# Memory attention: selection on GpSimd, the context as the moving operand, and the row sum in the matmul

### Which function is being tuned?

```python
qkv = x @ W_qkv.T
Q = qkv[..., :D]
scores = coef * jnp.einsum('bsd,bnd->bsn', Q, K_mem)          # K_mem = V_mem = ctx_2048
scores = scores - jnp.max(scores, axis=-1, keepdims=True)
thr = jax.lax.top_k(scores, clip_k)[0][..., -1:]               # clip_k = 54
scores = jnp.where(scores < thr, -jnp.inf, scores)
att = jax.nn.softmax(scores, axis=-1)
out = jnp.einsum('bsn,bnd->bsd', att, V_mem)
return out @ W_o.T                                             # added to x
```

### Which lines change?

GpSimd takes over the comparison with the cut (into a bf16 tile laid over `work`) and the product with the exponentials, in two instructions; VectorE only copies the cut. The context tile gets a 257th column of ones. The mix has the turned weights as the stationary operand and the context as the moving one, with rows of batch b as its result and the row sum as column 257; these rows are copied, turned by two transposes, copied again and then projected. In TensorE's turn the weights of b-1 are turned after the scores of b+1, not before; the turning of the mixed rows and the projection stand within the context's turns, ahead of groups 3 and 5. In ScalarE's turn the sum of the mask (`look`) stands behind the context's copies, and the copy of the scores ahead of the exponentials. A few semaphore increments of the weights' preparation are dropped.

```diff
-    eng.dma_start(tile[:, 0:RUN, :], ctx[b, 0:RUN * P, :].rearrange("(p j) d -> p j d", p=P)).then_inc(sem, 16)
+    eng.dma_start(tile[:, 0:RUN, 0:D], ctx[b, 0:RUN * P, :].rearrange("(p j) d -> p j d", p=P)).then_inc(sem, 16)
...
-    C = [g.sb(f"ctx{u}", [P, CHUNKS, D]) for u in range(CS)]
+    C = [g.sb(f"ctx{u}", [P, CHUNKS, D + 1]) for u in range(CS)]
...
+    cut = [g.sb(f"cut{u}", [S, 1]) for u in range(2)]
+    mixed = g.sb("mixed_rows", [S, D + 1])
+    kept = work[:].bitcast(BF16)[:, 0:L]
...
+            def weigh(b, u):
+                pool.wait_ge(chain, (b + 1) * LINKS)
+                stand_alone(pool, g.passed)
+                pool.wait_ge(att_ready, b + 1)
+                stand_alone(pool, g.passed)
+                pool.tensor_scalar(kept, sc[u][:], cut[u][:, 0:1], None, ALU.is_ge).then_inc(gated, 1)
+                pool.wait_ge(exp_done, b + 2)
+                pool.wait_ge(gated, b + CS + 1)
+                pool.tensor_tensor(att[:], kept, att[:], ALU.mult).then_inc(att_ready, 1)
...
+            with pool.Fori(1, PAIRS - 2) as i:
                 for u in range(2):
+                    b = i * 2 + u
+                    weigh(b, u)
+                    pool.wait_ge(s_full, b + 2)
+                    copy_queries(b + 3, 1 - u)
+                    residual(b - 2, u)
...
-            def short_rows(b):
+            def short_rows(b, last=False):
                 pe.wait_ge(short_ready, b + 1)
+                if not last:
+                    pe.wait_ge(sb_full, b + 2)
                 pe.matmul(short_sum, short[:], t["ones"][0:S, 0:1], start=True, stop=True).then_inc(short_full, 1)
...
-                    if finish is not None and n == 1:
+                    if finish is not None and n == 3:
+                        turn_mixed(finish)
+                    if finish is not None and n == 5:
                         project(finish)
...
             def mix(b, u):
-                pe.wait_ge(at_free, (b + 1) * AT + 2)
-                for k in range(KC):
-                    for j in range(CHUNKS):
-                        last = pe.matmul(ov[:, k * P:k * P + S], C[u][0:WIDTH[j], j, k * P:(k + 1) * P], attT[0:WIDTH[j], j, :],
-                                         start=(j == 0), stop=(j == CHUNKS - 1))
+                pe.wait_ge(at_free, (b + 1) * TURNS + 2)
+                for j in range(CHUNKS):
+                    last = pe.matmul(ov[0:S, 0:D + 1], attT[0:WIDTH[j], j, :], C[u][0:WIDTH[j], j, :],
+                                     start=(j == 0), stop=(j == CHUNKS - 1))
                 last.then_inc(pv_full, 1)
+            def turn_mixed(b):
+                pe.wait_ge(o_ready, b + 1)
+                pe.wait_ge(at_free, (b + 1) * TURNS + 1)
                 for k in range(KC):
+                    last = pe.transpose(at[0][:, k * S:(k + 1) * S], mixed[:, k * P:(k + 1) * P], t["ident"][0:S, 0:S])
+                last.then_inc(at_full, 1)
...
             def turn(b, i, u, first=False):
                 turn_context(b + 1, i + (u + 2) // CS, (u + 2) % CS, None if first else b - 2)
-                turn_weights(b - 1, u)
                 pe.wait_ge(sb_full, b + 1)
+                pe.wait_ge(chain, (b - 1) * LINKS + SEARCH + 3)
                 scores(b + 1, (u + 2) % CS)
+                turn_weights(b - 1)
                 mix(b - 1, u)
                 short_rows(b)
...
             def turn(b, i, u, again=True):
-                copy_context(b + 1)
-                if again is not None:
-                    copy_y(b - 2, u, again)
-                copy_weights(b - 1, 1 - u)
+                copy_context(b + 1, False, None if again is None else b - 2, u, again)
+                look(b, i, u)
+                copy_weights(b - 1)
+                copy_scores(b + 1, 1 - u)
                 exps(b, u)
-                copy_scores(b + 1, 1 - u)
                 copy_mix(b - 1)
-                look(b, i, u)
...
                 with dve.If(rows > 0):
+                    dve.wait_ge(att_ready, b + 1)
+                    stand_alone(dve, g.passed)
                     search(sc[u][:], work[:])
+                    keep_cut(u)
+                    ch.taken()
                 with dve.Else():
-                    dve.sem_inc(chain, SEARCH)
-                ch.n = n + SEARCH
-                dve.wait_ge(exp_done, b + 1)
-                dve.scalar_tensor_tensor(out=att[:], in0=sc[u][:], scalar=top[:, CLIP_K - 1:CLIP_K], in1=att[:],
-                                         op0=ALU.is_ge, op1=ALU.mult, accum_out=esum[u][:]).then_inc(att_ready, 1)
+                    dve.sem_inc(chain, SEARCH + 1)
+                ch.n = n + SEARCH + 1
```

More of the change, by code:

```diff
@@ L137, in prepare_weights @@
     copied, rows_in, dve_chain, act_done = g.sem("wt_copied"), g.sem("rows_in"), g.sem("prep_chain"), g.sem("prep_act")
-    pool_chain, own_rows = g.sem("prep_pool"), g.sem("row_copied")
+    pool_chain = g.sem("prep_pool")
     with nc.Block() as block:
@@ L221, in _ @@
                 act.wait_ge(row_done, i + 1)
-                act.activation(t[f"{n}_row"][:], steps_row[n][0:S, 0, :], ACT.Copy).then_inc(own_rows, 1)
+                act.activation(t[f"{n}_row"][:], steps_row[n][0:S, 0, :], ACT.Copy)
             act.wait_ge(gate_turned, 1)
-            act.activation(t["gT"][:], turned["wk"][:, 0, 0:KC * E].rearrange("p (k e) -> p k e", k=KC), ACT.Copy).then_inc(own_rows, 1)
-            act.activation(t["b1_all"][:], turned["wk"][:, 0, E * FC:2 * E * FC], ACT.Copy).then_inc(own_rows, 1)
+            act.activation(t["gT"][:], turned["wk"][:, 0, 0:KC * E].rearrange("p (k e) -> p k e", k=KC), ACT.Copy)
+            act.activation(t["b1_all"][:], turned["wk"][:, 0, E * FC:2 * E * FC], ACT.Copy)
         @block.tensor
@@ L373, in load_context @@
 def load_context(eng, tile, ctx, b, sem):
-    eng.dma_start(tile[:, 0:RUN, :], ctx[b, 0:RUN * P, :].rearrange("(p j) d -> p j d", p=P)).then_inc(sem, 16)
-    eng.dma_start(tile[0:REST, RUN, :], ctx[b, RUN * P:L, :]).then_inc(sem, 16)
+    eng.dma_start(tile[:, 0:RUN, 0:D], ctx[b, 0:RUN * P, :].rearrange("(p j) d -> p j d", p=P)).then_inc(sem, 16)
+    eng.dma_start(tile[0:REST, RUN, 0:D], ctx[b, RUN * P:L, :]).then_inc(sem, 16)
 def memory_attention(g, t, w, ct_dram):
@@ L401, in memory_attention @@
     nmax = g.sb("nmax", [S, 1])
-    esum = [g.sb(f"esum{u}", [S, 1]) for u in range(2)]
+    cut = [g.sb(f"cut{u}", [S, 1]) for u in range(2)]
+    mixed = g.sb("mixed_rows", [S, D + 1])
+    kept = work[:].bitcast(BF16)[:, 0:L]
     rinv = [g.sb(f"rinv{u}", [S, 1]) for u in range(2)]
@@ L410, in memory_attention @@
     ov = g.ps("ov", [P, BANK])
-    y = ov[0:S, D:2 * D]
-    short_sum = at[0][0:1, BANK - 1:BANK]
+    y = at[0][0:S, D:2 * D]
+    short_sum = sp_[0:1, len(BLOCKS) * BANK - 1:len(BLOCKS) * BANK]
     FIRST = B - GROUP
@@ L429, in memory_attention @@
     tr_full, tr_free = [g.sem(f"ctr_full{r}") for r in range(2)], [g.sem(f"ctr_free{r}") for r in range(2)]
-    chain, nmax_ready, exp_done, att_ready = g.sem("topk_chain"), g.sem("nmax_ready"), g.sem("exp_done"), g.sem("att_ready")
-    at_full, at_free, pv_full, oT_ready = g.sem("at_full"), g.sem("at_free"), g.sem("pv_full"), g.sem("oT_ready")
+    chain, nmax_ready, gated = g.sem("topk_chain"), g.sem("nmax_ready"), g.sem("scores_gated")
+    exp_done, att_ready = g.sem("exp_done"), g.sem("att_ready")
+    at_full, at_free, pv_full, o_ready = g.sem("at_full"), g.sem("at_free"), g.sem("pv_full"), g.sem("mixed_ready")
     y_full, y_done, added, rinv_done = g.sem("y_full"), g.sem("y_done"), g.sem("scaled_added"), g.sem("rinv_done")
@@ L440, in memory_attention @@
     AT = CHUNKS // 4
+    TURNS = AT + 1
+    SEARCH = 2 * ROUNDS - 1
+    LINKS = 1 + SEARCH + 1 + 1 + SEARCH + 1
     with nc.Block() as block:
@@ L480, in _, with copy_queries @@
         def _(pool):
-            def copy_queries(i, u):
-                pool.tensor_copy(qb[u][:], t["QT"][:, :, bass.ds((i * 2 + u) * S, S)]).then_inc(qb_full, 1)
+            def copy_queries(b, u):
+                pool.tensor_copy(qb[u][:], t["QT"][:, :, bass.ds(b * S, S)]).then_inc(qb_full, 1)
+            def weigh(b, u):
[7 more added lines that the diff above has]
+                pool.tensor_tensor(att[:], kept, att[:], ALU.mult).then_inc(att_ready, 1)
             def residual(b, u):
@@ L485, in residual @@
                 stand_alone(pool, g.passed)
-                pool.wait_ge(rinv_done, b + 1)
+                pool.wait_ge(rinv_done, b + 2)
                 stand_alone(pool, g.passed)
@@ L490, in residual @@
                 pool.tensor_tensor(t["X"][:, b, :], yb[u][:], t["X"][:, b, :], ALU.add).then_inc(added, 1)
+            for u in range(CS):
+                pool.memset(C[u][:, :, D:D + 1], 1.0).then_inc(gated, 1)
             for u in range(2):
[L493 to L497, removed]
-                for u in range(2):
-                    pool.wait_ge(s_full, i * 2 + u - 1)
-                    copy_queries(i, u)
-                    residual(i * 2 + u - 4, u)
```

(146 more changed lines are left out.)

### What did one profiled run look like?

The page is one execution under the profiler, slowest core; times in us unless marked ns, Lnnn a source line. Parts: engine busy times, 40 slices in busy tenths (PEclk is TensorE's granted clock), DMA queues, the critical chain, the costliest instruction groups (busy, mean ns, idle before and its releaser), DMA issues. The chain is left out here.

```text
span 3220.1 us, 78844 instructions
## 1 busy us (share of the span) xinstructions
PE 2917.4 (91%) x29424; PEld 1971.1 (61%) x29424; DVE 1978.0 (61%) x5707; ACT 1648.3 (51%) x2573; POOL 714.0 (22%) x818
## 2 busy tenths in 40 slices
PE   3699969988999995899999999999999999999967
PEld 2466646666666663466666666666666666666645
DVE  3477888882444445565656566665656666565758
ACT  2455535542243443455556565555556555555567
POOL 0010101110000002322323232232323233232227
PEclk6899989987999997999999999999999999999989
DMA  2555535532011012545354444535354453535321
GB/s 65 179 193 197 198 132 205 190 114 94 22 46 30 25 32 80 142 108 133 87 134 103 118 125 113 130 92 134 98 124 118 114 129 96 139 89 130 79 66 42
DMA packets 117024, 358.03 MB, mean 111 GB/s; under 512 B 12019, under 2 KB 43695, under 8 KB 108335
## 3 DMA queue, kind: packets, MB, share of 16 engines
q1 hardware_dynamic: 116782, 354.37, 39.2%
HBM read 143.82 MB, written 68.55 MB: 66 GB/s over the span
## 5 line engine op out<-in xcount | busy, mean ns | idle before, releaser
L1699 DVE TENSOR_REDUCE block_max<-front 100x1 f32<-100x512 f32 (+1 forms) x1536 | 961.2, 653 | 686.2 <-PE front L1469 682.2
L1627 ACT ACTIVATE probs<-hs 128x800 f32<-128x800 f32 (+1 forms) x768 | 619.9, 837 | 100.4 <-PE hs L1505 98.5
L1469 PE MATMUL front<-k_stack,hq_stack 96*100 96x512 bf16 (+1 forms) x1536 | 511.2, 377 | 20.4 <-DVE block_max L1699 13.9
L1676 POOL TENSOR_TENSOR k_rest<-k_rest,k_parts 128x512 f32<-128x512 f32 (+1 forms) x192 | 211.3, 1101 | 1174.2 <-ACT k_parts L1608 1173.3
L1505 PEld LDWEIGHTS hs<-hq_stack,k_stack 99*128 99x128 bf16 x6144 | 355.9, 98 | 104.8 <-ACT probs L1627 12.4
L1505 PE MATMUL hs<-hq_stack,k_stack 99*128 99x100 bf16 x6144 | 404.2, 207 | 3.3 <-ACT probs L1627 2.1
L1457 PE MATMUL front<-wvT,hctxT 128*128 128x256 f32 x1536 | 383.7, 393 | 3.8 <-ACT k_rest L1606 2.2
L1452 PE MATMUL front<-hctxT,wkT 128*128 128x512 f32 (+1 forms) x768 | 358.9, 591 | 20.2 <-DMA hctxT<-context_turned 16.1
L1612 ACT ACTIVATE values<-front 128x512 f32<-128x512 f32 x192 | 114.6, 597 | 462.8 <-PE front L1457 462.8
L1521 PE MATMUL hacc<-probs,values 128*17 128x100 f32 x12288 | 345.8, 251 | 6.1 <-ACT probs L1627 5.6
L1521 PEld LDWEIGHTS hacc<-probs,values 128*17 128x17 f32 x12288 | 247.1, 97 | 164.6 <-issue 136.3
(11 more groups left out here) (274 smaller groups left out, 3356.6 us busy)
## 6 DMA issues: line engine op xcount, KB each, us to landing
k_stack<-k_parts SPq DMA_DIRECT2D x384, 361.0 KB, 7.0
context_turned<-ctxT SPq DMA_DIRECT2D x32, 1444.0 KB, 6.9
hctxT<-context_turned SPq DMA_DIRECT2D x32, 1444.0 KB, 11.2
ctx<-in_ctx_dram SPq DMA_DIRECT2D x32, 1408.0 KB
mask<-in_mask_BxSxS_ff_dram SPq DMA_DIRECT2D x32, 564.1 KB
q_stacks<-q_stackT SPq DMA_DIRECT2D x32, 300.0 KB, 2.6
hq_stack<-q_stacks SPq DMA_DIRECT2D x64, 150.0 KB, 2.2
W<-in_L_ffn_w_dram SPq DMA_DIRECT2D x4, 1024.0 KB, 6.0
```

Source lines behind the costliest of these rows:

```text
L1469: last = pe.matmul(r[0:S, 0:m], QS[u][0:STACK, h, :], KS[u][0:STACK, h, c:c + m], start=True, stop=not masked)
L1627: act.activation(pr[v % PRS][0:WIDTH[j], :, :], sc[v % 2][0:WIDTH[j], :, 0:HQ * S], ACT.Exp).then_inc(e_done, 1)
L1676: pool.tensor_tensor(rest, rest, kparts[:, 0, k, c:c + z], ALU.subtract).then_inc(mid_done, 1)
L1699: dve.tensor_reduce(bmax[:, h, n:n + 1], r[0:S, 0:BLOCKS[n][1]], AX.X, ALU.max).then_inc(free[i % RING], 1)
```

### How long did it take before?

| | before |
|---|---|
| Time, median of 3 runs | 3216.75 us (3213.35 to 3217.31) |
| The profiled execution's own time | 3221.87 us |
| Its span in the trace | 3220.1 us |
| TensorE busy | 2917.4 us (91%) |
| VectorE busy | 1978.0 us (61%) |
| ScalarE busy | 1648.3 us (51%) |
| GpSimd busy | 714.0 us (22%) |
| Mean granted TensorE clock | 0.96 |
| An ordinary turn of memory attention, from the count of short rows at 501.73 us to the next at 519.66 us | 17.93 us |

### What was expected?

The prediction took TensorE's own order to bound each turn, at 18.3 us instead of 17.93. It summed 3217 + 10 for some 30 turns + 5 at the end = 3232 us, and predicted 3231, range 3194 to 3262.

### Did it help?

Slower: a run takes 0.77% more time than it did.

The changed kernel takes 3242.41 us (median of 4 runs, 3235.65 to 3244.96) where the kernel before, on the same chip, takes 3217.03. The ratio is 1.0077, with a 95% interval of 1.0063 to 1.0090: 25 us slower. A second time, on another occasion, it was 3240.55 against 3217.41, ratio 1.0074 (1.0057 to 1.0091).

What follows compares the result with a forecast made beforehand.

Steps and rivals of the forecast that it cites:

- VectorE stops being the limit: Ordinary turns of memory attention: VectorE loses the 1.72 us compare-and-multiply, so TensorE's 0.69 us wait for it goes.
- The uncovered copies cost 0.55 and 0.75 us: TensorE's turn: scores wait about 0.55 us for the last context copy, the mix 0.75 for the last weight copy.
- The mix falls by 0.8 us: Product with the context: 6.01 us become 5.2, as 24 passes of 257 columns at the scores' 0.84 ns a column.
- Turning the mixed rows, and two more copies, add 0.35 and 0.2 us: TensorE's turn: turning mixed rows adds about 0.35 us, ScalarE's two more copies within the context's turns about 0.2.
- GpSimd is barely in time: Each turn: GpSimd must deliver the weights about 10.4 us after the count; it starts at 1.5 and ends at 10.2.
- the 5.4 of the bound: GpSimd's comparison of 1,444 columns takes at most 5.4 us, reckoned from 0.96 us for 256 columns.
- The end costs 5 us: End of memory attention: 8.7 us replace 1.7 where nothing hides them, partly hidden, so 5 us more.
- 10 us forecast for turns: Ordinary turns: each grows from 17.93 to 18.3 us, 0.35 more for some 30 turns, 10 us.

### Why was the prediction right, and where its sum was wrong?

The change made the kernel 25 us slower (ratio 1.0077, interval 1.0063 to 1.0090), and the forecast was 3231 us, slower, with a range of 3194 to 3262. The main cause is TensorE's order: with the weights turned behind the scores, the last copy of the context and the last copy of the weights, both ScalarE's, run with TensorE waiting. Shown from both sides: that move alone, made in the kernel before, takes a turn from 17.93 to 18.71 us and the time to 3244.59; and the changed kernel with the weights turned ahead of the last block of the scores has turns of 17.25 instead of 18.13, and 3217.93 us, the time of before. The second run takes away only the wait ahead of the mix; the wait for the last context copy is shown by the first alone, where the trace names it (0.58 us).

Point by point:

- *VectorE stops being the limit.* Right. It had held the count back by 0.69 us in the turn of the table and by 0.57 on average over 19; afterwards it waits 1.2 to 1.7 us for the count itself. This gain was used up by the order before it could shorten anything.
- *The uncovered copies cost 0.55 and 0.75 us.* Right in mechanism, and nearly in size. The table gives one turn, from count to count, in the three orders; the move alone costs TensorE 0.75 ahead of the scores, 0.58 of it the wait for the last context copy, and 0.63 ahead of the mix.

| stretch of TensorE's turn, us | before | order moved alone | changed |
|---|---|---|---|
| count to the end of the context's turns and waits | 4.72 | 5.47 | 5.37 |
| scores | 4.85 | 4.90 | 4.89 |
| weights' turns and waits | 1.67 | 2.30 | 2.31 |
| mix | 6.00 | 6.04 | 5.56 |
| wait for VectorE | 0.69 | 0 | 0 |
| turn | 17.93 | 18.71 | 18.13 |

- *The mix falls by 0.8 us.* It fell by 0.44 to 0.48. The step that failed is the rate: a pass was costed at the scores' 0.84 ns a column, and 24 passes of 257 took 5.56 us, 0.90 ns a column. Without the 257th column it was 5.53, so the odd width isn't the reason; what is stays open.
- *Turning the mixed rows, and two more copies, add 0.35 and 0.2 us.* Mis-sized: the stretch with them is 5.37 us, and 5.47 without them in the moved order. TensorE waits for ScalarE's context copies there, and the two turns and the moved projection fill part of these gaps: between the context's groups it waits 0.49 us in the moved order and 0.25 here. The turn came out near the forecast (18.13 us for 18.3) in part by luck, since 0.65 us too much was reckoned here and nearly 0.4 too little for the mix.
- *GpSimd is barely in time.* It was in time with 1.3 us to spare: product done at 514.56, 8.6 us after the count, and first loaded by TensorE at 515.86. Its comparison of 1,444 columns took 3.93 us, not the 5.4 of the bound, and its product 2.94, not 3.3. With both back on VectorE the turn stayed at 18.13.
- *The end costs 5 us.* It cost 6.0: 4.8 for GpSimd's two instructions, which nothing hides there, and 1.2 that stays with them back on VectorE.
- *The fill was left out of the sum.* This step was missing. Up to the second count, while the pipeline fills, the change costs 6 us, as much as all turns together (6.2). With this left out, 10 us forecast for turns that cost 6.2, and 5 to 7 us that are not placed, the nearness of the total (3231 for 3242) is partly luck too.

The end, in the timeline of the kernel before, from the last count to the weights' turns:

```profile
...
717.01 0.19 PE L511 MATMUL at<-ones,short 100*1 100x1 f32 x2 [0.81 <-DVE short L791]
...
718.47 1.72 DVE L803 SCALAR_TENSOR_TENSOR att<-scores,top,att 100x1444 f32<-100x1444 f32 x1 [1.08 <-DVEq L799]
...
720.25 2.45 PE L545 MATMUL at<-ident,att 100*128 100x100 f32 x12 [1.10 <-DVE att L803]
...
```

and in that of the changed kernel:

```profile
...
724.56 0.19 PE L542 MATMUL scores_ps<-ones,short 100*1 100x1 f32 x2
...
726.22 3.93 POOL L494 TENSOR_SCALAR work<-scores,cut 100x1444 bf16<-100x1444 f32 x1 [10.14 <-DVEq L867]
...
730.30 2.94 POOL L497 TENSOR_TENSOR att<-work,att 100x1444 f32<-100x1444 bf16 x1 [0.15 <-POOL work L494]
...
733.30 2.45 PE L580 MATMUL at<-ident,att 100*128 100x100 f32 x12 [5.18 <-POOL att L497]
...
```

From count to weights it is 3.24 us before and 8.74 after.

The fill, in the timeline of the kernel before:

```profile
...
126.85 1.28 ACT L666 ACT_TABLE_LOAD   x1
...
128.15 1.50 ACT L666 ACTIVATE att<-scores,nmax 100x1444 f32<-100x1444 f32 x1
...
133.66 0.19 PE L511 MATMUL at<-ones,short 100*1 100x1 f32 x2
...
137.06 3.63 PE L523 MATMUL ctr<-ident,ctx 128*128 128x128 f32 x16 [2.19 <-ACT ctxT L651]
...
```

and in that of the changed kernel:

```profile
...
128.85 1.37 ACT L706 ACTIVATE scores<-scores_ps 100x1444 f32<-100x1444 f32 x1 [5.35 <-PE scores_ps L567]
130.24 1.28 ACT L716 ACT_TABLE_LOAD   x1
130.37 0.19 PE L542 MATMUL scores_ps<-ones,short 100*1 100x1 f32 x2 [1.55 <-ACT scores L706]
...
134.96 3.71 PE L556 MATMUL ctr<-ident,ctx 128*128 128x128 f32 x16 [3.38 <-ACT ctxT L700]
...
```

GpSimd is not what the fill pays: its first product ends at 139.77, and TensorE turns it at 146.44; with both instructions back on VectorE the fill took no less (61.4 us, 1.3 of them from a lower clock, against 60.1). The count now waits 1.55 us for the copy of the scores. ScalarE's load of its function table and the exponentials, which ran beside the scores before, stand behind that copy, so TensorE waits 3.38 us for the next context copies instead of 2.19. ScalarE goes on to the second context only when the store of the first has landed, and this came 1.3 us later: 24.4 us after the first turn of a context row, where before it was 23.1. The order of the turn adds 1.6, and the faster mix takes off 0.4. That is 5.3 of the 6 us.

The rest is TensorE's clock. Three stretches of the changed kernel around turn 1 (busy us of TensorE, its weight loads, VectorE, ScalarE and GpSimd, then TensorE's granted clock):

```profile
...
130.00:134.90 4.90, 1.21 (x10) 0.97 (x10) 2.47 (x27) 4.87 (x7) 2.16 (x1) 0.86 0.01 2
134.90:139.40 4.50, 3.71 (x16) 2.89 (x17) 3.80 (x30) 2.98 (x7) 4.35 (x2) 0.50 0.47 128
139.40:146.40 7.00, 7.00 (x12) 2.69 (x13) 5.68 (x15) 1.13 (x2) 0.67 (x2) 0.69 0.51 211
...
```

TensorE idles most of the first stretch, the clock falls to 0.50 in the second (1.2 of its 2.4 GHz), and the scores run at 0.69 and take 7.0 us; before, they ran at 1.00 and took 4.9. But before, the scores ahead of the first count had run at 0.76 and taken 6.5 us, where here they took 5.1, so only 0.7 us of this is a loss. In the second trace of the changed kernel the scores ahead of the second count ran at 1.00, and the stretch from first to second count was 2.1 us shorter; but that trace had lost 2.1 us ahead of the first count.

Turns, fill and end add up to 18 to 19 us, and a late start in one trace and an early one in the other made the first pair look like 13. The medians differ by 23 to 25. The last 5 to 7 are not placed: two traces of one kernel differ by up to 3 us ahead of memory attention and up to 2 behind it, and each median stands on other executions than the traces.

The turns alone carry only 6 of those 18 us, but it is there that the order was paid, against what the end of the wait for VectorE and the faster mix gave: with the wait ahead of the mix covered, the 30 turns took 548.8 us, 15.3 less than before, instead of 570.3, 6.2 more.

### What carries over to other kernels?

Where one engine works in order and another copies its results, a stage between producer and reader is the cover of a copy: when it is moved, look at which copy it covered, on both sides, and price the wait before the gain. Freeing an engine that holds the limit by 0.69 us brings at most that, and the next limit is the order of the fuller engine. Work handed to a slower engine was hidden in the steady turns here and paid at the last one (4.8 us). At the first turns it was other waits that cost as much (6 us), so both ends belong in the sum.

### What did the runs show of the hardware?

GpSimd's time does not follow the columns alone: a comparison with a per-row scalar, a product, and a scaling by a per-row scalar, in the changed kernel between 300 and 680 us (groups by line and shape | busy us, mean ns | idle before):

```profile
...
L494 POOL TENSOR_SCALAR work<-scores,cut 100x1444 bf16<-100x1444 f32 x20 | 78.6, 3931 | 205.7 <-DVEq L867 172.6 <-DVE cut L824 33.1
L497 POOL TENSOR_TENSOR att<-work,att 100x1444 f32<-100x1444 bf16 x20 | 58.9, 2946 | 1.7 <-POOL work L494 0.2
L504 POOL TENSOR_SCALAR y_rows<-y_rows,rinv 100x256 f32<-100x256 f32 x20 | 18.6, 929 | 0.0
...
```

The comparison takes 2.72 ns a column over 1,444, the product over the same columns 2.04, and the scaling of 256 columns 3.6: a bound scaled up from a short instruction was 1.5 us too long. The two instructions together take 6.88 us, where VectorE did the same in one of 1.72. The Trainium skill, GPSIMD Engine Reference, section "Engine selection", puts GpSimd at about half VectorE's speed for operations with two inputs; here the fused VectorE instruction makes the gap four times.

VectorE hardly slowed beside GpSimd. While GpSimd compared and multiplied, VectorE searched the segments and began the search of their candidates:

```profile
...
L843 DVE MAX8 candidates<-scores 100x8 f32<-100x30 f32 x880 | 87.2, 176 | 28.2 <-DVEq L867 27.3 <-DVE cut L824 0.9
...
L809 DVE MAX8 top<-candidates 100x8 f32<-100x384 f32 x20 | 11.2, 561 | 2.9
...
```

That is 176 and 561 ns, where the kernel before, with no such work on GpSimd, has 174 and 561. The Trainium skill, SBUF — State Buffer, section "Who interferes with whom", says that a VectorE instruction with at most one input from SBUF, outside its two-port modes, does not contend with GpSimd. The trace agrees, within 2 ns. What GpSimd's instructions take without VectorE beside them no run shows.

The context's load in rows of 1,024 bytes raised the packets of the whole run from 117,024 to 157,982. The landing of the turned context's store went from a median of 6.9 us to 8.4; the changed kernel with long rows has 7.3. No ordinary turn waited for either. At the start the short rows held up the queue: the issue of a load took up to 8.36 us on SyncE, where before none took over 0.5, and the first store of the turned context was issued 9 us after its last copy, at 109.41 us, where before, and in the changed kernel with long rows, it followed at once.
